# Four projections moved to the up-projections' banks, and the order of the work on each engine rewritten, in a software-pipelined audio tower

## The diff under test

- W, A, the second W projection and K write banks 4 and 5 instead of 2, 3 and 0. W and A are issued after the third chunk's state product, W's second stage and K between the fourth chunk's read and its `sa`; the up-projection of expert 1 waits until the tanh of W, the square and the copy of K have read these banks. `project_wk` now waits for A's tanh too.
- The order of calls changes on TensorE, ScalarE and VectorE. Level 2 of the inverse (its `z` on TensorE, its `t` copy on ScalarE) crosses into the next iteration, `finish` moves from the start of an iteration to the end of the one before, and the two one-element "seat" activations (Exp and Gelu) stand side by side between `gelu` 9 and `gelu` 10, from iteration 3 on.
- Some waits are added or dropped to fit.

The diff; the rest of the list of VectorE is cut (its `written_up`, `mask`, `weigh` and `head_*` calls change places among themselves, and `key_hat` and `written_hat` change theirs):

```diff
--- before.py
+++ after.py
@@ -399,6 +399,8 @@
                 if h == 0:
                     if exists(shifted(q, -2)):
                         pe.wait_ge(S["h2_ready"], nth(shifted(q, -2), "h2_ready"))
+                    elif later(q):
+                        pe.wait_ge(S["x1T_ready"], nth(before(q), "x1T_ready"))
                     pe.wait_ge(S["x_loaded"], nth(q, "x_loaded"))
                 else:
                     pe.wait_ge(S["xT_ready_v"], nth(q, "xT_ready_v"))
@@ -449,34 +451,36 @@
 
             @of_quad
             def project_wa(q):
-                if later(q):
-
-                    pe.wait_ge(S["st_ready"], nth(before(q), "st_ready"))
-                    pe.wait_ge(S["o_ready"], nth(before(q), "o_ready"))
+                if exists(shifted(q, -2)):
+                    pe.wait_ge(S["act_done"], nth(shifted(q, -2), "act_done", 2))
+                elif later(q):
+                    pe.wait_ge(S["hats_ready"], nth(before(q), "hats_ready"))
                 pe.wait_ge(S["mix_w"], nth(q, "mix_w"))
                 pe.wait_ge(S["mix_a"], nth(q, "mix_a"))
                 for r in range(2):
-                    last = mm(filled(bank[2][dup[1 - r], :]), block(W_W1, r), filled(xm[dup[r], M_W, :]), start=True, stop=True)
+                    last = mm(filled(bank[4][dup[1 - r], :]), block(W_W1, r), filled(xm[dup[r], M_W, :]), start=True, stop=True)
                 last.then_inc(S["w1_proj"], 1)
                 for r in range(2):
-                    last = mm(filled(bank[3][dup[r], :]), w_a[dup[r], dup[r]], filled(xm[dup[r], M_A, :]), start=True, stop=True)
+                    last = mm(filled(bank[5][dup[r], :]), w_a[dup[r], dup[r]], filled(xm[dup[r], M_A, :]), start=True, stop=True)
                 last.then_inc(S["a_proj"], 1)
 
             @of_quad
             def project_wk(q):
                 pe.wait_ge(S["w1_act"], nth(q, "w1_act"))
+                pe.wait_ge(S["a_act"], nth(q, "a_act"))
                 pe.wait_ge(S["mix_k"], nth(q, "mix_k"))
                 for r in range(2):
-                    last = mm(filled(bank[2][dup[1 - r], :]), block(W_W2, r), filled(low_w[dup[r], :]), start=True, stop=True)
+                    last = mm(filled(bank[4][dup[1 - r], :]), block(W_W2, r), filled(low_w[dup[r], :]), start=True, stop=True)
                 last.then_inc(S["w2_proj"], 1)
                 for r in range(2):
-                    last = mm(filled(bank[0][dup[r], :]), block(W_K, r), filled(xm[dup[r], M_K, :]), start=True, stop=True)
+                    last = mm(filled(bank[5][dup[r], :]), block(W_K, r), filled(xm[dup[r], M_K, :]), start=True, stop=True)
                 last.then_inc(S["k_proj"], 1)
 
             @of_quad
             def norms(q):
 
-                pe.wait_ge(S["w_act"], nth(q, "w_act"))
+                if later(q):
+                    pe.wait_ge(S["o_ready"], nth(before(q), "o_ready"))
                 pe.wait_ge(S["kk_sq"], nth(q, "kk_sq"))
                 pe.wait_ge(S["r_act"], nth(q, "r_act"))
                 for c in range(NCH):
@@ -488,14 +492,12 @@
             @of_quad
             def project_g(q):
                 pe.wait_ge(S["mix_g"], nth(q, "mix_g"))
-                pe.wait_ge(S["a_act"], nth(q, "a_act"))
                 pe.wait_ge(S["kk_max"], nth(q, "kk_max"))
                 for a in range(2):
                     mm(filled(bank[2 + a]), w_g1[dup[a], :], filled(xm[dup[a], M_G, :]), start=True, stop=True).then_inc(S["g1_proj"], 1)
 
             @of_quad
             def project_v(q):
-                pe.wait_ge(S["k_act"], nth(q, "k_act"))
                 pe.wait_ge(S["mix_v"], nth(q, "mix_v"))
                 pe.wait_ge(S["kk_max"], nth(q, "kk_max"))
                 for c in range(NCH):
@@ -772,6 +774,9 @@
                         pe.wait_ge(S["h2_ready"], nth(q, "h2_ready"))
                 else:
                     pe.wait_ge(S["act_done"], nth(q, "act_done", 2 * e))
+                if e == 1 and exists(shifted(q, 2)):
+                    for evicted in ("w_act", "kk_sq", "k_act"):
+                        pe.wait_ge(S[evicted], nth(shifted(q, 2), evicted))
                 for a in range(2):
                     mm(filled(bank[4 + a]), w_up[dup[a], e, :], filled(xnT[dup[a], :]), start=True, stop=True).then_inc(S["up_done"], 1)
 
@@ -793,10 +798,11 @@
 
                 q0, q1, q2, q3, q4 = quads(i)
                 turn_x(q0, 0)
+                level_z(q1, 2)
                 turn_xn(q2)
-                level_t(q1, 2)
                 turn_x(q0, 1)
                 level_y(q1, 3)
+                level_t(q1, 2)
                 router(q2)
                 level_z(q1, 3)
                 conv(q0, 0, range(0, 2))
@@ -814,62 +820,61 @@
                 hat(q1, 1, kh)
                 chunk_bonus(q1)
                 chunk_sa(q1, 0)
+                gates(q2)
                 chunk_state(q1, 0)
+                up(q2, 0)
                 chunk_o(q1, 0)
                 chunk_r(q1, 1)
-                gates(q2)
                 chunk_sa(q1, 1)
+                turn_x1(q0)
                 chunk_state(q1, 1)
                 chunk_o(q1, 1)
-                up(q2, 0)
                 chunk_r(q1, 2)
-                turn_x1(q0)
                 chunk_sa(q1, 2)
+                chunk_o(q1, 2)
                 chunk_state(q1, 2)
-                chunk_o(q1, 2)
-                chunk_r(q1, 3)
-                chunk_sa(q1, 3)
-                up(q2, 1)
-                chunk_o(q1, 3)
                 if i == 0:
                     late_weights()
+                project_wa(q0)
+                chunk_r(q1, 3)
+                project_wk(q0)
+                chunk_sa(q1, 3)
                 read_and_bias(q0, q2)
-                project_wa(q0)
-                project_wk(q0)
-                up(q2, 2)
+                chunk_o(q1, 3)
+                up(q2, 1)
                 norms(q0)
                 down(q2, 0)
+                up(q2, 2)
+                project_v(q0)
                 project_g(q0)
-                project_v(q0)
                 up(q2, 3)
                 down(q2, 1)
                 turn_inverse_norms(q0)
+                down(q2, 2)
                 projections_3(q0)
+                head_norm(q1)
                 up(q2, 4)
-                down(q2, 2)
-                head_norm(q1)
-                down(q2, 3)
-                up(q2, 5)
                 scores(q0, 0)
                 scores(q0, 1)
-                up(q2, 6)
-                down(q2, 4)
+                out_proj(q1)
                 scores_n(q0)
-                out_proj(q1)
+                up(q2, 5)
+                down(q2, 3)
                 level_y(q0, 0)
                 x_first(q0)
+                up(q2, 6)
+                level_z(q0, 0)
+                down(q2, 4)
                 down(q2, 5)
-                level_z(q0, 0)
-                up(q2, 7)
                 level_y(q0, 1)
                 level_t(q0, 0)
+                up(q2, 7)
+                level_z(q0, 1)
                 down(q2, 6)
-                level_z(q0, 1)
                 down(q2, 7)
                 level_y(q0, 2)
                 level_t(q0, 1)
                 turn_ffn(q2)
-                level_z(q0, 2)
 
             def late_weights():
                 pe.wait_ge(w_loaded, 48)
@@ -941,27 +946,27 @@
             @of_quad
             def projected_1(q):
                 act.wait_ge(S["w1_proj"], nth(q, "w1_proj"))
-                activation(filled(low_w), filled(bank[2]), ACT.Tanh).then_inc(S["w1_act"], 1)
+                activation(filled(low_w), filled(bank[4]), ACT.Tanh).then_inc(S["w1_act"], 1)
 
             @of_quad
             def projected_w(q):
                 act.wait_ge(S["w2_proj"], nth(q, "w2_proj"))
-                activation(filled(sig_w), filled(bank[2]), ACT.Tanh, scale=0.5, bias=half(B_W)).then_inc(S["w_act"], 1)
+                activation(filled(sig_w), filled(bank[4]), ACT.Tanh, scale=0.5, bias=half(B_W)).then_inc(S["w_act"], 1)
 
             @of_quad
             def square_k(q):
                 act.wait_ge(S["k_proj"], nth(q, "k_proj"))
-                activation(filled(kk2), filled(bank[0]), ACT.Square, scale=v(K_K)).then_inc(S["kk_sq"], 1)
+                activation(filled(kk2), filled(bank[5]), ACT.Square, scale=v(K_K)).then_inc(S["kk_sq"], 1)
 
             @of_quad
             def projected_a(q):
                 act.wait_ge(S["a_proj"], nth(q, "a_proj"))
-                activation(filled(aT), filled(bank[3]), ACT.Tanh, scale=0.5, bias=half(B_A)).then_inc(S["a_act"], 1)
+                activation(filled(aT), filled(bank[5]), ACT.Tanh, scale=0.5, bias=half(B_A)).then_inc(S["a_act"], 1)
 
             @of_quad
             def projected_k(q):
                 act.wait_ge(S["k_proj"], nth(q, "k_proj"))
-                copy(filled(kT), filled(bank[0])).then_inc(S["k_act"], 1)
+                copy(filled(kT), filled(bank[5])).then_inc(S["k_act"], 1)
 
             @of_quad
             def projected_g(q, a):
@@ -997,6 +1002,8 @@
```

(119 more changed lines are left out.)

## What the kernel has to compute

```python
h = relu(conv(x) + b_k)                               # 64 sequences, 248 tokens, 64 channels
x1 = layernorm(h); delta = shifted(x1) - x1
xr, xw, xk, xv, xa, xg = [x1 + delta * x_mix[i] for i in range(6)]
r = xr @ W_r;  k = xk @ W_k;  v = xv @ W_v
w = DECAY_SCALE * sigmoid(tanh(xw @ A_w) @ B_w + b_w); decay = exp(w)
a = sigmoid(xa @ A_a @ B_a + b_a)                     # the step size
g = sigmoid(xg @ A_g) @ B_g
kk = normalised(k * k_k);  k = k * (1 + (a - 1) * k_a)
# for each token: S = S * decay + (S @ -kk) (kk * a)^T + v k^T;  o = S @ r
h = h + (groupnorm(o) + sum(r * k * r_k) * v) * g @ W_o
xn = layernorm(h) * gamma + beta
y = sum over e of w_full[e] * (gelu(xn @ W1[e] + b1[e]) @ W2[e] + b2[e])   # top 2 of 8, softmax
out = h + y
```

## Where the time went without the edit

| | before |
|---|---|
| median of 3 runs | 1063.34 us (1061.74 to 1066.1) |
| the profiled execution's own time | 1063.01 us |
| its span in the trace | 1061.2 us |
| TensorE (PE) busy | 920.0 us, 87% |
| VectorE (DVE) busy | 782.6 us, 74% |
| ScalarE (ACT) busy | 548.1 us, 52% |
| GpSimd (POOL) busy | 142.4 us, 13% |
| chain that ended last, by engine | PE 62%, ACT 16%, DVE 9%, issue 8% |
| mean granted clock of TensorE | 0.965 |

### One profiled run, no edit

One profiled execution on the slowest core, in us unless ns is written; L12 is line 12 of the kernel. 1 busy time (PEld: TensorE's weight loads), 2 busy tenths in 40 slices (PEclk: granted clock), 3 DMA queues, 4 the chain that ended last, 5 costly groups with the idle time before them and its releaser, 6 DMA issues.

```text
span 1061.2 us, 36069 instructions
## 1 busy us (share of the span) xinstructions
PE 920.0 (87%) x15878; PEld 538.3 (51%) x15878; DVE 782.6 (74%) x1676; ACT 548.1 (52%) x1010; POOL 142.4 (13%) x93
## 2 busy tenths in 40 slices
PE   3677899999998999999999999999999999998654
PEld 2354655547464655546364555646464554646221
DVE  2537679696978879696978879696878869696632
ACT  1335266464646456474646556474746556464422
POOL 2101121011112110111112111111112111110100
PEclk9598999999999999999999999999999999999967
DMA  3000042431515132331515142241614243141442
GB/s 129 2 22 2 22 113 55 100 89 44 149 33 152 36 109 60 96 98 40 153 32 143 44 105 66 84 109 33 160 32 133 52 99 73 45 129 31 142 120 60
DMA packets 68699, 84.77 MB, mean 80 GB/s; under 512 B 18624, under 2 KB 35008, under 8 KB 68544
## 3 DMA queue, kind: packets, MB, share of 16 engines
q1 hardware_dynamic: 68544, 82.47, 28.7%
HBM read 77.87 MB, written 4.59 MB: 78 GB/s over the span
## 4 chain that ended last, share of the span: by engine, by line
PE 62%; ACT 16%; DVE 9%; issue 8%; POOL 2%; DMA 1%; POOLq 0%; SPq 0%; ACTq 0%; DVEq 0%
PE psum L426 9%; PE psum L776 9%; PE psum L390 8%; PE psum L783 7%; PE psum L599 4%; PE psum L567 3%; PE psum L614 3%; ACT hid L1065 3%; DVE hid L1439 3%; PE psum L665 2%; POOL x_sum L361 2%; ACT L1065 2%; ACT L1000 2%; PE psum L470 2%; ACT XT L1023 2%
## 5 line engine op out<-in xcount | busy, mean ns | idle before, releaser
L1065 ACT ACTIVATE hid<-psum,rest 128x496 f32<-128x496 f32 x256 | 162.7, 678 | 96.4 <-PE psum L783 81.9
L1439 DVE TENSOR_TENSOR hid<-hid,gate_in 128x496 f32<-128x496 f32 x256 | 163.3, 666 | 21.8 <-DMA gate_in<-gate_rows 11.8
L776 PE MATMUL psum<-xnT,w_up 64*128 64x496 f32 x512 | 144.5, 642 | 25.0 <-ACT hid L1065 24.9
L783 PE MATMUL psum<-hid,rest 128*64 128x496 f32 x512 | 135.2, 608 | 5.6 <-DVE hid L1439 3.7
L367 POOL TENSOR_TENSOR st<-st,first 128x8 f32<-128x8 f32 x32 | 58.2, 1817 | 534.4 <-DVE st L1178 534.4
L776 PEld LDWEIGHTS psum<-xnT,w_up 64*128 64x128 f32 x512 | 39.2, 187 | 77.9 <-ACT hid L1065 71.3
L1016 ACT COPY X<-psum 128x512 f32<-128x512 f32 x64 | 37.5, 586 | 61.3 <-PE psum L614 61.3
L1321 DVE TENSOR_TENSOR Y<-psum,rest 128x512 f32<-128x512 f32 x80 | 55.1, 689 | 17.0 <-PE psum L599 17.0
L1212 DVE SCALAR_TENSOR_TENSOR xm<-delta,first,x1T 128x512 f32<-128x512 f32 x96 | 67.3, 745 | 0.0
L599 PEld LDWEIGHTS psum<-X,NA 64*64 64x64 f32 x2560 | 45.1, 134 | 39.5 <-ACT X L1016 25.4
L1331 DVE COPY sa<-psum 128x128 f32<-128x128 f32 x64 | 18.7, 292 | 58.3 <-PE psum L665 58.3
(11 more groups left out here) (207 smaller groups left out, 2006.5 us busy)
## 6 DMA issues: line engine op xcount, KB each, us to landing
gate_in<-gate_rows SPq DMA_DIRECT2D x128, 512.0 KB, 5.2
xin<-in_x SPq DMA_DIRECT2D x16, 512.0 KB, 4.2
out<-y SPq DMA_DIRECT2D x64, 62.0 KB
front<-in_front SPq DMA_DIRECT2D x1, 865.0 KB, 5.9
rest<-in_rest SPq DMA_DIRECT2D x1, 601.0 KB, 6.9
w_up<-in_up SPq DMA_DIRECT2D x1, 512.0 KB, 7.7
gate_rows<-gateT SPq DMA_DIRECT2D x32, 16.0 KB
first<-in_first SPq DMA_DIRECT2D x1, 336.0 KB, 4.4
```

What stands on the lines that cost most here:

```text
L776: mm(filled(bank[4 + a]), w_up[dup[a], e, :], filled(xnT[dup[a], :]), start=True, stop=True).then_inc(S["up_done"], 1)
L783: last = mm(filled(bank[7][dup[a], :]), w_down[:, e, :], filled(hid[:, e % 2, a, :]), start=False, stop=(e == EXPERTS - 1), skip_group_che ...
L1065: activation(filled(hid[:, e % 2, a, :]), filled(bank[4 + a]), ACT.Gelu, bias=b_up[:, e:e + 1]).then_inc(S["act_done"], 1)
L1439: tt(filled(hid[:, e % 2, a, :]), filled(hid[:, e % 2, a, :]), filled(gate_in[:, e % GATE_SLOTS, a, :]), ALU.mult).then_inc(S["weighted"], 1)
```

## A guess before measuring

TensorE, busy 55.68 of 60 us, left at most 4.3 us a period to win. The terms summed to 1063 + 7 + 3 = 1073 us; it took 1067, range 1043 to 1087, as small waits are easily oversized.

## On the chip

Change in run time: +0.96%.

The change made the kernel slower: 1074.82 us median of 4 runs (1071.83 to 1079.1) against 1062.84 us (1061.74 to 1066.1) for the kernel before, ratio 1.0096, 95% interval 1.0067 to 1.0125. (The table of the kernel before has three of these four runs, hence its median of 1063.34.) The traces' spans are 1071.9 and 1061.2 us.

What follows compares the result with a forecast made beforehand.

Steps and rivals of the forecast that it cites:

- The sum of the steady period: Per quad in the steady state: 1.3 us of closed gaps against 1.8 us of new waits, so 0.5 us worse.
- The wait for W and A to be mixed: Before the third state update: two mixes cost about 1.35 us, of which TensorE sees an estimated 0.7 us.
- The wait of the key projection for two ScalarE passes: Key projection waits for two 0.6 us passes, covered only by the third chunk's read: about 0.8 us.
- The wait of the norms for the r copy: After the key projection, the norms wait for the r copy: about 0.3 us a period.
- The gains of 1.3 us: TensorE gaps closed each period by freed banks, a dropped tanh wait and an earlier x_sum: together some 1.3 us.
- the 0.66 us wait: The second pair's wait for the tanh on TensorE, 0.66 us, was to go.
- the 0.5 us expected there: Turning the new x ahead of the last T should start the x_sum addition about 0.5 us sooner.
- wait of W and A for banks 2 and 3: Projections of W and A would no longer wait for the older quad's output to leave these banks; no separate size.
- The two extra table loads: ScalarE, Exp then Gelu inside the experts: 2.6 us, hidden in the steady state, 2 to 3 us once in the drain.
- The prediction's sum: Whole kernel: 1063 us plus 7 for some 15 longer periods plus 3 for the drain, giving 1073 us.
- the list of what the change opens: New TensorE waits each period: mixes of W and A 0.7, key projection 0.8, norms 0.3, together 1.8 us.
- The way to the other side: Earlier decay scan and keys, matmuls cover the waits, 1.3 us a period kept: about 1044 us; chance of faster 0.33.

## Review

### Why the prediction was right in direction and short in size

The main cause of the measured 12 us is one that the prediction did not have: TensorE waits for its own instructions. They come by DMA in blocks of 256 (126 packets of 16,384 bytes for 32,277 instructions; in each long quad the late instruction is number 192 to 194 modulo 256), and the change turns the gates (the experts' weights, turned on TensorE ahead of their loads) one step earlier in the chunk recurrence, so the four gate loads of 512 KB start about 1.4 us earlier in the quad, at 14.4 us of it, and keep the DMA engines 61% busy for 7 us from 15.5 us on. A block asked for at 15.7 to 17.4 us then starts to arrive 6.4 to 7.5 us later, TensorE runs out, and is held up by 0.4 to 1.8 us; in one traced quad half clock followed. In the trace of the changed kernel this is about 8.5 us over 12 periods, against 0.3 us before. With two of the four loads held back and nothing else changed it was 0.8 us, and the kernel took 1.0022 of the time before instead of 1.0096. With the gates turned at their old place it was 0.5 us, though that kernel as a whole took 1.0107, with a longer period and more half clock. In the kernel before, blocks asked for at 16.0 and 16.9 us still came ahead of the loads. Those asked for from 17.2 us on came as late, but the next boundary was just far enough: 9.4 us on, where the new order of TensorE makes it 8.8. So about half of it, the four quads whose block is asked for at 17.1 to 17.4 us, with 4.4 of the 8.5 us, needs, by estimate, the shorter block beside the loads; the rest comes of the earlier loads alone.

**The sum of the steady period, 0.5 us longer: right, measured 0.37**, by terms that partly missed and made up for each other. One by one:
- The wait for W and A to be mixed, put at 0.7 us: 0.61.
- The wait of the key projection for two ScalarE passes, put at 0.8 us: 0.93 for the step size's tanh. This is the main part of what made the clean period longer: with that wait moved behind the second decay projection the period was 59.99 us, against 60.42 with it and 60.04 before.
- The wait of the norms for the r copy, put at 0.3 us: not there. What was overlooked stood in the diff, expert 1's up-projection waiting for the shared bank, 0.58 us, just ahead of the norms, whose own wait of 0.34 us before the change went.
- The gains of 1.3 us: the 0.66 us wait went, and the three waits around the start of the next convolution fell from 0.96 us together to 0.19, more than the 0.5 us expected there. No wait of W and A for banks 2 and 3, which was also to go, stood in the trace before. One more gain was not counted, 0.93 us before the sixth up-projection became 0.36 us before the fifth. Several other waits of 0.2 to 0.5 us appeared among the levels. TensorE's idle time rose from 4.32 to 5.12 us a period, more than the period grew, since its busy time fell by 0.4 us for the same products, for a reason that was not looked for.

**The two extra table loads, hidden in the steady state: right; 2 to 3 us in the drain: too much.** Without them the clean period was the same 60.42 us. The drain was 2.9 us shorter, which looks like the forecast, but the step that they stand on was 0.7 us shorter (3.48 us for 4.17), and most of the rest went with 11 us less of half clock.

**The time.** The prediction's sum gave 1073 us and the run 1074.8, by chance. Its own terms as the runs show them are 0.37 us a period, 5.6 us over its 15 periods, and 0.7 us in the drain, which from 1063 us make about 1069; the 8.3 us of pauses and the 3.2 us by which the fill was shorter were both absent from it. It then took 1067 for 1073 because small waits are easily oversized. For the terms that it had, that was near; for the kernel it was 8 us short. The step that fell short is therefore the list of what the change opens, in which a block of instructions that comes late stood at nothing.

**The way to the other side**, 1.3 us a period kept because matmuls cover the new waits, did not happen. The waits of 0.61, 0.93 and 0.58 us stood open, and even with the tanh wait moved the period was only 0.05 us shorter than before the change.

**The fill** was 3.2 us shorter, and nothing was forecast of it. The windows of 96 to 110 us, before and then after, show the clock (the number behind the five engines' pairs):

```profile
96.00:110.00 14.00, 11.76 (x134) 7.80 (x138) 10.70 (x19) 7.69 (x12) 3.48 (x2) 0.51 0.01 2
```

```profile
96.00:110.00 14.00, 9.73 (x212) 6.89 (x207) 12.62 (x24) 4.61 (x9) 3.64 (x2) 1.00 0.01 3
```

Half clock (1.2 GHz) was granted there before, full clock after; quad 1 took 56.2 and 51.5 us. In the traces of the other kernels that had full clock there it took 51.5 us again, and with stretches of half clock of 3.4 to 10.2 us 51.9 to 53.3. That the new order changed the clock is not shown. The kernel with loads 2 and 3 held back had half clock for 17 us ahead of quad 3, the changed kernel for 31 and the kernel before for 41, and their quad 3 began at 179.5, 182.7 and 186.0 us; and the kernel before alone varied from run to run by 15 us, at mean clocks of 0.953 to 0.971. One trace of each cannot put such a difference down to the change.

### What to carry to other kernels

In an unrolled kernel like this one, with 32,277 TensorE instructions, the instructions themselves come through a DMA queue, a block at a time: here four large loads that started 1.4 us earlier starved the engine, which waits for none of them. Periods that differ from quad to quad with "issue" ahead of the slow instruction are the sign; count the instructions modulo the block and look when its fetch packet starts, then thin the burst. When two products stand one behind the other, write each wait directly before the product that needs it: that gave back 0.43 us a period here. And before a few microseconds of fill or drain are put down to a change, compare how long half clock was granted in each trace.

### What was not expected of the hardware

- A 16 KB instruction fetch took about 1.05 us (median) by its packet, but started up to 7.5 us after TensorE crossed the boundary when four 512 KB loads were queued. In none of the late cases of the kernels before and after did TensorE pass the next boundary sooner than 2.2 us after the packet's start.
- In the steady state of the kernel after, a pause of 0.81 us at 880.3 us, behind a stretch with two other waits, was followed by half clock, and the next down-projection and up-projection took 1.9 us each instead of about 1.1. Windows of 2 us of the kernel after:

```profile
878.00:880.00 2.00, 1.52 (x29) 0.70 (x29) 1.93 (x4) 1.59 (x4) 0.00 (x0) 1.00 0.56 200
880.00:882.00 2.00, 1.67 (x11) 0.50 (x11) 2.00 (x5) 0.90 (x2) 1.07 (x1) 0.64 0.70 137
882.00:884.00 2.00, 2.00 (x6) 0.51 (x4) 1.79 (x4) 0.00 (x0) 1.03 (x2) 0.51 0.28 85
```

  That quad took 63.06 us, 2.64 more than a clean one, of which the pause itself is about 1.0. Stretches of half clock of 3.4 us stand in the steady state of four of the five traces with many pauses, and of none of the three without.
- 62 one-column float32 products are 124 passes with 124 weight loads, and took 13.4 us as TensorE's first work, from 5.8 us on.
